# An adaptive-norm transformer block on one core: four query/key units split on VectorE, six on GpSimd

### Which function is being tuned?

```python
mod = (silu(c) @ wmod).reshape(1, 6, 1, -1)            # c is (1, 512), wmod (512, 3072)
sa, ca, ga, sb, cb, gb = (mod[:, j] for j in range(6))
ga, gb = ((2 * (g >= 0) - 1) * maximum(abs(g), 0.25) for g in (ga, gb))

def bitnet_linear(x, weight, scale_param):
    s = maximum(mean(abs(weight), axis=1), 1e-08)
    y = (x @ sign(weight / s[:, None]).T) * (s * scale_param)
    return nan_to_num(y, nan=0.0, posinf=1e6, neginf=-1e6)

h = layernorm(x) * (1 + ca) + sa                       # x is (1, 1024, 512)
q, k, v = (bitnet_linear(h, w, scale) ...)             # 32 query heads, 8 key/value heads, 16 wide
out = softmax(q @ k.T / sqrt(16)) @ v                  # 4 query heads share one key head
x = x + ga * bitnet_linear(out, o_weight, o_scale)
h = layernorm(x) * (1 + cb) + sb
x = x + gb * (top2_of_16_experts(h) + shared_expert(h))
```

### What does the change do?

Only two key units and two query units go through VectorE (`EARLY`); the two value units follow at once. The other six query units are computed later, from two float32r parts of the normalised input: ScalarE rounds it (`h_hi`), GpSimd takes the remainder (`h_lo`), and each unit then sums products of sign weights with both parts. GpSimd makes them finite and splits them with eight operations a unit and sends them off by its own DMA queue (`split_late`), during the attention; copies of the values for groups 0 and 1 stand between the first of them, and its other work follows the sixth. The modulation columns and the row sums of the weights are computed as columns directly, with weights of 128 by 128 and one moving column, in place of rows that ScalarE copies and TensorE transposes. The second half of the input is loaded before the first part of the modulation weights. The 46 leading slots are cut into 16 shares, which alternate with halves of the sums, the rows, the columns, and with the late units. SyncE's loads are in a new order, and those of later groups wait for the late stores.

```diff
...
 TILES = (TOPK * S - E) // P + E
+EARLY = 4
+V_UNITS = 2
+LATE_UNITS = 2 * QK_TILES - EARLY
+ALL_UNITS = EARLY + V_UNITS + LATE_UNITS
+PIECES = 10 + LATE_UNITS
...
+        h_lo = nc.alloc_sbuf_tensor_at("h_lo", [P, KC, S], f32r, offset=r3_at)
+        h_hi = nc.alloc_sbuf_tensor_at("h_hi", [P, KC, S], f32r, offset=rx_at)
+        sign_r = nc.alloc_sbuf_tensor_at("sign_r", [P, KC, D + 2 * KV], f32r, offset=sgu_at)
...
         xn = r2[:].rearrange("p (t n) -> p t n", n=D)
+        late = r2[:, 0:3072].rearrange("p (u n) -> p u n", n=HALF)
+        late_hi = r2[:, 3072:4096].rearrange("p (b n) -> p b n", b=2)
...
             load_x(0)
+            load_x(1)
             sp.dma_start(wmod_sb[:, :, 0:2 * D], wmod_k[:, :, 0:2 * D]).then_inc(wmod_in[0], 16)
-            load_x(1)
             sp.dma_start(signw, wqkv).then_inc(w_in, 16)
             sp.dma_start(qk_sc[:], qk_scale).then_inc(small_in, 16)
...
+            store_parts(0)
+            store_parts(1)
+            sp.wait_ge(k_ones, 1)
             for b in range(2):
-                sp.wait_ge(parts_out[b], PARTS_OUT)
-            load_max(0, 0, 0)
+                sp.wait_ge(parts_out[b], 32)
+            load_k(0, 0)
+            store_parts(2)
+            store_parts(3)
+            sp.wait_ge(cols_mm, 3)
+            for half in range(2):
+                sp.wait_ge(parts_out[half], 64)
+                load_q(0, 0, half)
+            load_k(1, 1)
             for half in range(2):
                 load_q(1, 1, half)
+            load_max(0, 0, 0)
+            def late_tile(m):
+                for half in range(2):
+                    sp.wait_ge(late_out[2 * m + half], 64)
...
                     sp.wait_ge(scores, g * 32 + 16)
+                    if first:
+                        late_tile(0)
                     load_q(g + 2, par, 0)
...
+            group(1, 1)
+            late_tile(1)
+            late_tile(2)
+            with sp.Fori(1, 3) as i:
+                group(i * 2, 0)
                 group(i * 2 + 1, 1)
-                group(i * 2 + 2, 0)
...
-            pool.wait_ge(v_ones, 1)
+            def split_late(u):
+                v, hi = late[:, u, :], late_hi[:, u % 2, :]
+                pool.wait_ge(late_read, u + 1)
+                if u >= 2:
+                    pool.wait_ge(late_out[u - 2], 64)
+                link(nc.gpsimd.tensor_scalar(hi, v, 0.0, 0.0, ALU.mult, ALU.is_equal))
+                link(nc.gpsimd.tensor_scalar(hi, hi, 1.0, BIG / FLT_MAX, ALU.mult, ALU.add))
+                link(nc.gpsimd.tensor_scalar(sign_row, v, 0.0, FLT_MAX, ALU.max, ALU.min))
+                link(nc.gpsimd.tensor_scalar(v, v, 0.0, -FLT_MAX, ALU.min, ALU.max))
+                link(nc.gpsimd.tensor_tensor(v, v, sign_row, ALU.add))
+                link(nc.gpsimd.tensor_tensor(v, v, hi, ALU.mult))
+                link(nc.gpsimd.tensor_copy(hi.bitcast(f32r), v))
+                link(nc.gpsimd.tensor_tensor(v, v, hi, ALU.subtract))
+                cols = slice(u % 2 * HALF, (u % 2 + 1) * HALF)
+                for b in range(2):
+                    r = slice(b * G * DH, (b + 1) * G * DH)
+                    for part, src in ((0, hi), (1, v)):
+                        pool.dma_start(q_parts_d[2 * (u // 2 + 1) + b, part, :, :, cols].rearrange("d h n -> (d h) n"),
+                                       src[r]).then_inc(late_out[u], 16)
+            pool.wait_ge(v_ready, 2)
+            for n in range(2 * KC):
+                half, k = divmod(n, KC)
+                cols = slice(half * HALF, (half + 1) * HALF)
+                pool.wait_ge(hi_ready, n + 1)
+                nc.gpsimd.tensor_tensor(h_lo[:, k, cols], hT[:, k, cols], h_hi[:, k, cols].bitcast(f32), ALU.subtract)\
+                    .then_inc(lo_ready, 1)
+            def copy_v(g, par):
+                nc.gpsimd.tensor_copy(vg[:, par], v_sb[:, :, bass.ds(g, 1), :].rearrange("p t a n -> p t (a n)"))\
+                    .then_inc(vg_ready, 1)
+            split_late(0)
+            copy_v(0, 0)
+            split_late(1)
+            copy_v(1, 1)
+            for u in range(2, LATE_UNITS):
+                split_late(u)
             pool.wait_ge(o_scaled, 1)
             pool.wait_ge(small_in, 48)
...
-            pool.wait_ge(mod_read, 1)
+            pool.wait_ge(mod_read, 2)
             keep_from_zero(rows[:, 0, :])
...
-            pool.wait_ge(mod_mm, 6)
+            keep_from_zero(rows[:, 1, :])
+            pool.wait_ge(mod_mm, 2)
             nc.gpsimd.memset(c_bc[:], 0.0).then_inc(zero_ready, 1)
...
+                pool.wait_ge(parts_out[b], 64)
+            def load_experts(expert, count):
                 pool.dma_start(wgu_sb[:, bass.ds(expert, count), :], wgu[:, bass.ds(expert, count), :])\
                     .then_inc(wgu_in, 16)
...
-            group_v(0, 0, 0, 2)
-            group_v(1, 1, 2, 2)
+            load_experts(0, 2)
+            load_experts(2, 2)
...
+            act.wait_ge(w_in, 16)
+            nc.scalar.activation(absw, signw, ACT.Abs).then_inc(abs_ready, 1)
+            act.wait_ge(abs_ready, 1)
+            nc.scalar.activation(sign_r[:], signw, ACT.Sign).then_inc(sign_ready, 1)
+            def round_h(n):
+                half, k = divmod(n, KC)
+                cols = slice(half * HALF, (half + 1) * HALF)
+                act.wait_ge(hT_ready, n + 1)
+                nc.scalar.activation(h_hi[:, k, cols], hT[:, k, cols], ACT.Copy).then_inc(hi_ready, 1)
+            act.wait_ge(scales_ready, 1)
+            for n in range(EARLY):
+                act.wait_ge(qkv_mm, n + 1)
+                if n >= 2:
+                    act.wait_ge(parts_ready, n - 1)
+                nc.scalar.activation(zq[:, n % 2, :], ps[:, 2 + n % 2, :], ACT.Copy,
+                                     scale=scol[:, n // 2:n // 2 + 1]).then_inc(qkv_read, 1)
+                round_h(2 * n)
+                round_h(2 * n + 1)
             act.wait_ge(wo_in, 16)
...
-            for n in range(2 * QK_TILES):
+            act.wait_ge(w_sums, 1)
+            nc.scalar.activation(o_mean, ps[:, 4, :], ACT.Copy, scale=1.0 / D).then_inc(o_scaled, 1)
+            act.wait_ge(mod_mm, 1)
+            nc.scalar.activation(rows[:, 0, :], ps[:, 0, :], ACT.Copy).then_inc(mod_read, 1)
+            act.wait_ge(mod_mm, 2)
+            nc.scalar.activation(rows[:, 1, :], ps[:, 0, :], ACT.Copy).then_inc(mod_read, 1)
+            for u in range(LATE_UNITS):
+                n = EARLY + V_UNITS + u
                 act.wait_ge(qkv_mm, n + 1)
...
+                nc.scalar.activation(late[:, u, :], ps[:, 2 + n % 2, :], ACT.Copy,
+                                     scale=scol[:, 2 + u // 2:3 + u // 2]).then_inc(late_read, 1)
...
-            for n in range(FIRST_UNITS):
+            for n in range(EARLY):
                 split_unit(n)
...
+            for half in range(V_UNITS):
+                scale_v(half)
+            period(0, first=True, divisors=(), wait_sent=False, stop=LEAD)
             mod_columns()
...
-            def mod_as_row(j, o, lhsT):
-                for k in range(KC):
-                    last = mm(o, lhsT(k), wmod_sb[:, k, j * D:(j + 1) * D], k, KC)
-                last.then_inc(mod_mm, 1)
...
+            def mod_as_columns(o, j, chunks=range(KC)):
+                for n in chunks:
+                    for k in range(KC):
+                        last = mm(o[:, n:n + 1], wmod_sb[:, k, j * D + n * P:j * D + (n + 1) * P], c_si[:, k:k + 1], k, KC)
+                if KC - 1 in chunks:
+                    last.then_inc(cols_mm, 1)
...
+                mod_as_columns(ps[:, 1, KC * j:KC * (j + 1)], j)
+            transpose_xn(1)
             pe.wait_ge(abs_ready, 1)
+            for n in range(QK_TILES):
+                w = D if n == 0 else (n - 1) * P
+                for k in range(KC):
+                    mm(ps[:, 0, n:n + 1], absw[:, k, w:w + P], ones[:, 0:1], k, KC)
             for k in range(KC):
-                mm(ps[:, 0, :], ones[:], absw[:, k, 0:D], k, KC)
...
+                last = mm(ps[:, 0, KV:2 * KV], ones[:], absw[:, k, D + KV:], k, KC)
+            last.then_inc(cols_mm, 1)
+            def unit(n):
+                o = ps[:, 2 + n % 2, :]
+                m, half = divmod(n, 2)
+                if n < 2:
                     pe.wait_ge(hT_ready, KC * (half + 1))
...
+                elif n < EARLY + V_UNITS:
+                    pe.wait_ge(qkv_read, n - 1)
+                if n < EARLY:
                     w = D if m == 0 else (m - 1) * P
                     for k in range(KC):
...
+                        last = mm(o, sign_r[:, k, w:w + P].bitcast(f32), hT[:, k, half * HALF:(half + 1) * HALF], k, KC)
                 else:
                     for t in range(4):
                         for k in range(KC):
                             a = half * HALF + t * P
...
+                            last = mm(o[:, t * KV:(t + 1) * KV], hT[:, k, a:a + P], sign_r[:, k, D + KV:].bitcast(f32), k, KC)
                 last.then_inc(qkv_mm, 1)
...
```

(163 more changed lines are left out.)

38 lines of the change are left out of this document (2 added, 36 removed).

### What does the profiler show before the change?

How to read it: one execution, slowest core, us unless ns; L and a number is a source line. 1 busy time by engine, 2 the same in 40 slices (tenths; PEclk the granted TensorE clock), 3 DMA queues, 4 the chain that set the end, 5 groups by cost and what they waited for, 6 DMA issues and landing times.

```text
span 761.1 us, 11131 instructions
## 1 busy us (share of the span) xinstructions
PE 685.9 (90%) x3168; PEld 318.9 (42%) x3169; DVE 512.5 (67%) x1018; ACT 351.5 (46%) x440; POOL 116.0 (15%) x118
## 2 busy tenths in 40 slices
PE   3899897999999999999999999995999999999993
PEld 2443264333333333333333332332664466667541
DVE  4485777899999999989899894079232234445245
ACT  2521001677776777767677778703410023333311
POOL 2004003200100101010010100045107100000064
PEclk9999868899999999999999999997679999999997
DMA  8636121712221522215125330151204234544354
GB/s 325 273 100 176 28 55 43 263 44 72 70 72 37 191 69 78 70 43 198 46 76 174 123 129 30 34 231 56 110 1 175 100 94 142 156 147 139 109 173 173
DMA packets 38764, 88.03 MB, mean 116 GB/s; under 512 B 9489, under 2 KB 10129, under 8 KB 37073
## 3 DMA queue, kind: packets, MB, share of 16 engines
q1 hardware_dynamic: 28080, 52.55, 22.3%
q0 software_dynamic: 6192, 27.00, 10.1%
q10 hardware_dynamic: 4464, 8.13, 2.9%
HBM read 55.28 MB, written 32.11 MB: 115 GB/s over the span
## 4 chain that ended last, share of the span: by engine, by line
PE 65%; DVE 20%; issue 6%; DMA 3%; POOL 3%; ACT 2%; DVEq 0%; POOLq 0%; SPq 0%; ACTq 0%
PE ps L1071 27%; DVE mxh L819 14%; PE ps L1240 14%; PE ps L1201 14%; PE ps L1403 3%; PE ps L1377 2%; POOL wgu_sb L542 2%; PE ps L1226 1%; PE ps L1397 1%; DVE tmp L915 1%; ACT rx L625 1%; PE ps L1097 1%; DMA wgu_sb<-moe_d,pos 1%; PE ps L1206 1%; DMA r<-inv_d 1%
## 5 line engine op out<-in xcount | busy, mean ns | idle before, releaser
L819 DVE TENSOR_REDUCE mxh<-ps 128x1 f32<-128x512 f32 x512 | 319.2, 681 | 45.5 <-PE ps L1201 39.1
L625 ACT ACTIVATE rx<-ps 128x1024 f32<-128x1024 f32 x256 | 250.4, 1022 | 100.4 <-PE ps L1226 99.9
L1201 PE MATMUL ps<-k_ring,q_ring 48*128 48x512 f32 x512 | 192.6, 461 | 20.3 <-DVE mxh L819 12.0
L1201 PEld LDWEIGHTS ps<-k_ring,q_ring 48*128 48x128 f32 x512 | 83.5, 186 | 190.2 <-DVE mxh L819 165.1
L1226 PE MATMUL ps<-q_ring,k_ring 50*128 50x512 f32 x512 | 150.4, 437 | 3.0 <-issue 1.6
L1240 PE MATMUL ps<-rx,r 128*32 128x512 f32 x1024 | 137.2, 608 | 0.8 <-ACT rx L625 0.7
L1071 PE MATMUL ps<-r,sgu_sb 128*128 128x512 f32 x208 | 97.5, 629 | 2.0 <-ACT r L652 2.0
L1226 PEld LDWEIGHTS ps<-q_ring,k_ring 50*128 50x128 f32 x512 | 71.5, 187 | 18.0 <-ACT rx L625 11.6
L486 POOL TENSOR_TENSOR r<-r (+1 forms) x16 | 20.4, 1277 | 331.7 <-DMA r<-inv_d 331.7
L1014 DVE TENSOR_SCALAR r<-ps,mcol 128x128 f32<-128x128 f32 x124 | 42.2, 403 | 32.6 <-PE ps L1377 32.6
L1071 PEld LDWEIGHTS ps<-r,sgu_sb 128*128 128x128 f32 x208 | 41.5, 202 | 53.1 <-issue 50.7
(11 more groups left out here) (164 smaller groups left out, 496.7 us busy)
## 6 DMA issues: line engine op xcount, KB each, us to landing
r<-rows_d SPq DMA_DIRECT2D x31, 256.0 KB, 2.9
moe_d<-r ACTq DMA_DIRECT2D x31, 256.0 KB, 2.1
rows_d<-c_bc POOLq DMA_DIRECT2D x3, 2560.0 KB, 11.9
wgu_sb<-in_wmod SPq DMA_DIRECT2D x1, 4096.0 KB, 23.1
q_parts_d<-wgu_sb SPq DMA_DIRECT2D x16, 256.0 KB, 3.2
q_ring<-q_parts_d SPq DMA_DIRECT2D x32, 128.0 KB, 2.7
o_d<-r SPq DMA_DIRECT2D x16, 256.0 KB, 2.1
r<-in_wd SPq DMA_DIRECT2D x1, 4096.0 KB, 12.8
```

The costliest lines, as they stand in the source:

```text
L625: nc.scalar.activation(probs[:, (2 * s + i) % 4, :], ps[:, 2 * i:2 * i + 2, :].rearrange("p b n -> p (b n)"), ACT.Exp, scale=DH ** -0.5).t ...
L819: V.reduce_max(mxh[:, half, at:at + 1], bank, AX).then_inc(max_read, 1)
L1201: T.matmul(bank, q_ring[rows_, par, half, i, t * P:(t + 1) * P], k_ring[rows_, par, kh * HALF:(kh + 1) * HALF], start=True, stop=True)\
```

### What were the times without the change?

| | |
|---|---|
| median of 3 runs | 762.9 us (761.35 to 763.02) |
| profiled execution | 762.62 us, span 761.1 us |
| busy, TensorE / VectorE / ScalarE / GpSimd | 685.9 / 512.5 / 351.5 / 116.0 us |
| chain that ended last, by engine | PE 65%, DVE 20%, issue 6%, DMA 3%, POOL 3%, ACT 2% |
| mean granted TensorE clock | 0.954 of full speed |
| DMA | 88.03 MB, mean 116 GB/s |

### Did it help?

Change in run time: +0.54%.

| | before | changed |
|---|---|---|
| median | 760.5 us (20 runs) | 765.5 us (20 runs) |
| ratio to before, 95% interval | 1 | 1.0054 (1.0028 to 1.008) |
| profiled execution | 762.62 us | 763.27 us |
| its span, mean granted clock | 761.1 us, 0.954 | 761.7 us, 0.946 |
| busy, TensorE / VectorE / ScalarE / GpSimd | 685.9 / 512.5 / 351.5 / 116.0 us | 681.0 / 495.6 / 352.8 / 196.3 us |

The kernel became about half a per cent slower. The forecast was 743 us. The lines that answer to those of before follow: the window of 62 to 131 us, for the earlier trace rows (the columns are start and end, length, then busy time and count of TensorE, its weight loads, VectorE, ScalarE and GpSimd, then granted clock, DMA share and GB/s).

A forecast was written before the change was run, and what follows sets the result against it. The prediction took the path before attention, where TensorE and VectorE block each other, as the bound: 18 us less there and a start 3 us sooner give 21, less a 3 us stall; it forecast 743 us, range 729 to 756.

The forecast's parts named there:

- 762.9 less 21 plus 3: Whole kernel: attention begins about 21 us earlier, near 110 us; GpSimd gives back one stall of 3 us.
- the price of the columns: Between first unit and first scores: two sets of columns, priced like a value unit, take 11 to 13 us.
- the new load order: Before the first unit: with direct columns, it should start that unit some 3 us sooner.
- The 78: From first unit to first scores: 78 us in place of 96, 18 less, estimated from rows.
- the forecast 110: Start of the attention: first scores near 110 us, about 21 us earlier than at 130.87.
- what GpSimd gives back: During attention: late splits delay the copy of group 2's values to near 200 us; one stall of 3 us allowed.
- the case of 800 us: During attention: GpSimd's operations run twice as long or delay VectorE's, group 2 waits about 60 us; slower given 0.05.
- The allowance of 6 us for waits and a reduced clock: Between first unit and first scores: 6 us for bank waits and a reduced clock, within the 78 us.
- Later stages stayed: After the stall allowed at group 2: later stages keep their time.

### Why was the prediction wrong?

The forecast was 743 us and the measured time 765.5 against 760.5. (The terms of the prediction, 762.9 less 21 plus 3, add up to 744.9, so its 743 lies 1.9 us below its own sum.) The changed kernel starts its attention 9.9 us earlier, at 121.0 in place of 130.9 us, where 21 were forecast, and loses 11.9 us again within the first two of the eight head groups, where 3 were allowed. Two things of the change make the difference between a gain and a loss: direct columns, in and behind which TensorE ran at half its rate for two stretches of 13 us, and bulk transfers that GpSimd releases late. With rows in place of the modulation columns the kernel took 754.0 us, 0.9939 of the kernel before; with the transfers issued early 758.0, 0.9973; with both 745.6, 0.9871 (0.9762 to 0.9981). The last time is near the 743 forecast, but the kernel before took 758.7 us beside it: by the ratio it is about half of the gain forecast, which was 743 of 762.9, or 0.974.

**The step that failed first: the price of the columns.** The prediction had the first unit start 3 us sooner, near 31.7 us, thanks to direct columns and the new load order, and 78 us pass from there to the first scores. In that stretch it took two sets of columns like a value unit each, 11 to 13 us. The 78 were nearly right, with 80.4 us (96.1 before); the start was not, with 40.6 us. So of the 11.3 us by which the first scores came later than forecast, 8.9 are the late first unit.

At the front the two sets of columns took 13.69 us for 64 records, 0.214 us each, where 16 of the same records took 1.95 us, 0.122 each, at 80.7 us. The rows that they replace took 7.07 us. In the stretch behind the units the price of the columns themselves was about right: four pieces took 1.95, 1.95, 3.57 and 3.57 us, 11.0 together. What the prediction left out is the clock that they ran at and left behind. The third of these pieces, and everything from there to 99 us, ran at a granted clock of 0.50, that is 1.2 GHz: a half gate row of four records took 3.67 us there and 1.98 at 99.5 us. The two value units, 5.7 us cheaper than allowed, hid part of this in the sum.

With rows again the clock stayed at 1.00 through 86 to 99 us and the first scores came at 110.5 us, 10.5 earlier. That this is the forecast 110 is luck in part: the first unit still started at 38.4 us, 6.7 later than forecast, and the stretch behind it took 72.1 us in place of 78. In that kernel the sums of the weights were still direct columns, 8.53 us for 40 records at a granted clock of 0.50. What rows for them would give was not measured. The Trainium skill, on the page "TensorE: Matmul & The Clock Gate", Part 1, says that the clock has two levels, and that how busy the engine has been of late sets which; the rows agree on the two levels, with 0.50 and 1.00 for the same window, and TensorE's record there has no idle time in either case.

**The second step that failed: what GpSimd gives back.** The prediction counted GpSimd's late work as a queue of operations that delays the copy of group 2's values to near 200 us, and allowed 3 us for it. That queue was priced well: a late split took 12.6 us, 14 forecast, and the copy came at 207.1 us without a stall. What cost time was a term that the prediction put at nothing, the transfers that GpSimd issues just ahead of that copy, 2 MB of expert weights and 2.8 MB of zeroed tiles from 201.4 us on, which in the kernel before went out at 135 us. They held an 8 KB load of softmax sums for 16.06 us; VectorE waited 4.07 us for it, TensorE's granted clock was 0.74 over 220 to 230 us behind the wait, and the second half of group 1 (the second head group) took 28.1 us in place of 22.6. Issued early, they left that half group at 22.6 us and the kernel at 758.0. Issued late in the otherwise unchanged kernel of before, they made a half group of 28.7 us and 764.2 us, 1.0051 of before (1.0009 to 1.0093). The Trainium skill, on "DMA: Bandwidth & Descriptors", section "Issuing engines are not separate DMA queues", says that transfers from any engine run on the same 16 DMA engines and interleave; the trace agrees, with 79.8% of the engines' time on GpSimd's queue from 201 to 220 us.

**A loss that the prediction named and gave to the other side: GpSimd's arithmetic delays VectorE.** It was part of the case of 800 us. That single operations are slowed is shown; what it costs in the end is small and not settled. Operations of VectorE on 16 columns took 1.24 and 1.12 us beside a GpSimd product, in place of 0.17, TensorE waited 1.59 us for the second, and behind that wait its granted clock was 0.54 for some 7 us. With the transfers early and six of eight operations of each split left out, the second half of group 0 took 22.6 us in place of 26.4, and the time fell from 758.0 to 754.5, with intervals that overlap. It depends on what meets what: with both other losses undone and all eight operations in place the same half group took 22.9 us. The long reductions out of PSUM did not slow down, at 683 ns in place of 681, and GpSimd's products took 1.28 us as ever. The Trainium skill, on "GPSIMD Engine Reference", section "Specifications", says that GpSimd shares its SBUF interfaces with VectorE and contends with VectorE instructions in a 2-port perf mode or with two SBUF inputs. The operation of 1.12 us has two SBUF inputs and agrees; in which mode that of 1.24 us ran, the trace does not show.

**What held.** The splits and the value units did leave the path: four units, then two value units in 7.3 us, where 13 were allowed. The late units cost 0.23 us a product at full clock, 0.24 forecast. The new load order did its part: the statistics of the second half of the input began at 11.3 us in place of 13.4, but the first unit waited behind the columns. The allowance of 6 us for waits and a reduced clock was nearly used up by one wait alone, 5.57 us for the first load of queries. Later stages stayed: from the end of group 1 to the last half group both kernels take 264.1 us.

**What stays open.** The first half of group 0 took 28.9 us in place of 26.4, and 28.7 to 30.2 in every variant of the changed kernel; one operation of 1.24 us in place of 0.17 explains about 1 us of it, and the rest has no cause shown. The profiled executions differ by 0.65 us and the medians by 5.0. The profiled execution of the changed kernel, 763.27 us, is one of its faster ones, and how often and how long TensorE falls to the half clock differs from run to run: the median of the mean granted clock is 0.933 over the 20 runs of the changed kernel, and 0.958 over 31 runs of the kernel before that were taken with the experiments. Which stretches lose more in the slower of these runs no trace here shows.

### What carries over to other kernels?

Work taken off the critical path is not the whole sum: ask what clock the new instructions run at and leave behind for the next ones. Where they are products of one moving column, as here, work out the sum once more with them and the stretch after them at the half rate. When an engine gets more to do, list what it used to issue afterwards, transfers above all, find the new time of that, and look at which small load on the chain will then be in flight. If the delayed work needs nothing from the new work, issue it first.

### What did the runs show of the hardware that was not expected?

- TensorE with no idle time in its record, 13.00 of 13.00 us from 86 to 99 us, stood at a granted clock of 0.50 in and behind products of 128 by 128 weights with one moving column; with products of 512 moving columns in their place it stood at 1.00, again with 13.00 us busy.
- From 15 to 28.6 us the clock column of the changed kernel reads 1.00, and yet its records of one moving column take 0.214 us; later they take 0.122 at 1.00, and with rows again 40 such records took 0.213 each where the column reads 0.50. There the pace of equal records is the better witness.
- An 8 KB load took 16.06 and 15.27 us, in two kernels, while GpSimd's queue moved 5.5 MB (201 to 220 and 203 to 220 us).
